# Sort operations of VectorE paced by a beat that GpSimd raises ahead of every second neighbour gather

**Profiler page.** How to read it: one execution, slowest core, us unless ns; L and a number is a source line. 1 busy time by engine, 2 the same in 40 slices (tenths; PEclk the granted TensorE clock), 3 DMA queues, 4 the chain that set the end, 5 groups by cost and what they waited for, 6 DMA issues and landing times.

```text
span 2427.5 us, 31504 instructions
## 1 busy us (share of the span) xinstructions
PE 1805.8 (74%) x8611; PEld 1514.9 (62%) x8611; DVE 1002.9 (41%) x3419; ACT 1014.9 (42%) x3213; POOL 1687.0 (69%) x1684
## 2 busy tenths in 40 slices
PE   1576777877777777775999999989898989860044
PEld 1566667767767766764887777766666766650033
DVE  8555545555555655565520222121212121212275
ACT  5655556656575566403532333322222222220033
POOL 2777777777777777772477777777777777777440
PEclk7555555555555555555579999999998999985577
DMA  8833333333333333344221221221212121211657
GB/s 254 234 94 98 94 96 100 99 97 100 99 99 100 98 98 98 98 118 128 83 62 41 58 57 39 53 57 34 57 34 58 33 58 33 58 42 23 227 189 282
DMA packets 144913, 229.45 MB, mean 95 GB/s; under 512 B 42314, under 2 KB 101465, under 8 KB 144644
## 3 DMA queue, kind: packets, MB, share of 16 engines
q0 software_dynamic: 65856, 112.98, 19.5%
q1 hardware_dynamic: 78916, 114.93, 13.7%
HBM read 166.83 MB, written 60.96 MB: 94 GB/s over the span
## 4 chain that ended last, share of the span: by engine, by line
POOL 64%; issue 20%; PE 6%; DVE 4%; DMA 3%; ACT 2%; POOLq 0%; DVEq 0%; SPq 0%; ACTq 0%
POOL regC L626 31%; POOL grow L652 31%; PE bank L1507 2%; PE bank L1539 1%; ACT regA L681 1%; POOL grow L666 1%; PE bank L1610 1%; PE bank L1530 1%; ACT regB L747 1%; PE bank L1521 1%; DMA regB<-x_d 1%; DMA regC<-x_d,regE 1%; PE bank L1483 0%; DVE iohi L890 0%; DVE regB L1403 0%
## 5 line engine op out<-in xcount | busy, mean ns | idle before, releaser
L626 POOL DMA_INDIRECT regC<-x_d,regE x782 | 814.5, 1042 | 285.7 <-issue 236.9
L652 POOL DMA_INDIRECT grow<-node_d,srt x784 | 760.8, 970 | 239.0 <-issue 239.0
L1507 PE MATMUL bank<-regC 128*128 128x64 f32 x3128 | 667.9, 402 | 312.2 <-DMA regC<-x_d,regE 295.2
L1507 PEld LDWEIGHTS bank<-regC 128*128 128x128 f32 x3128 | 639.9, 311 | 337.2 <-DMA regC<-x_d,regE 311.0
L698 ACT ACTIVATE ol<-iof,sint 128x128 bf16<-128x128 f32 x1024 | 405.3, 396 | 186.9 <-PE bank L1454 169.0
L1561 PE MATMUL bank<-regB,regC 128*128 (+2 forms) x1600 | 394.0, 400 | 63.1 <-ACT ol L791 63.1
L1118 DVE TENSOR_TENSOR regB<-regB,bank 128x128 f32 x782 | 223.9, 286 | 472.1 <-PE bank L1507 466.2
L1561 PEld LDWEIGHTS bank<-regB,regC 128*128 128x128 f32 x1600 | 304.0, 199 | 143.6 <-ACT ol L791 72.2
L1571 PE MATMUL bank<-regC,ol 128*128 128x256 f32 x1568 | 388.0, 391 | 0.5 <-ACT ol L791 0.5
L791 ACT ACTIVATE ol<-bank,b1s 128x256 f32<-128x256 f32 (+1 forms) x400 | 176.8, 476 | 480.3 <-PE bank L1572 470.9
L1571 PEld LDWEIGHTS bank<-regC,ol 128*128 128x128 f32 x1568 | 295.7, 194 | 71.9 <-issue 31.9
(11 more groups left out here) (292 smaller groups left out, 1380.1 us busy)
## 6 DMA issues: line engine op xcount, KB each, us to landing
y_d<-regA SPq DMA_DIRECT2D x49, 512.0 KB, 3.5
regB<-y_d SPq DMA_DIRECT2D x27, 512.0 KB, 6.2
x_d<-regA SPq DMA_DIRECT2D x14, 896.0 KB, 4.1
grow<-node_d,srt POOLq DMA_INDIRECT x784, 2.4
regC<-x_d,regE POOLq DMA_INDIRECT x782
sums_d<-regA SPq DMA_DIRECT2D x32, 384.0 KB, 3.4
regA<-in_x_dram SPq DMA_DIRECT2D x12, 896.0 KB, 11.1
regC<-y_d SPq DMA_DIRECT2D x21, 512.0 KB, 6.6
```

The lines of the kernel that those rows point to most:

```text
L626: pool.indirect_dma_start(rows[:, k % RS, :], None, x1_d, bass.IndirectOffsetOnAxis(ap=step_src[:, k:k + 1], axis=0)).then_inc(s_row[g % R ...
L652: pool.indirect_dma_start(gslot(h)[:, t, :], None, node_d, bass.IndirectOffsetOnAxis(ap=srcu[:, h * HT + t:h * HT + t + 1], axis=0)).then_ ...
L1507: ins = pe.matmul(slot(k)[:, m * WN:(m + 1) * WN], rows[:, k % RS, m * P:(m + 1) * P], onehot[:, k % OS, :], start=True, stop=True)
```

**Old kernel.**

| | us |
|---|---|
| time, median of 3 (lowest to highest) | 2420.39 (2419.28 to 2426.38) |
| the profiled execution: its own time, its span | 2429.27, 2427.5 |
| GpSimd busy in the span | 1687.0 |
| TensorE, VectorE, ScalarE busy | 1805.8, 1002.9, 1014.9 |
| gathers of the first layer (L626), 782 | 814.5 busy, 285.7 idle before them |
| sort operations (L1022, L1024), 306 | 210.0 busy |

**Task.**

```python
# x [6250, 256], 100000 edges (src, dst sorted by dst, edge_weight)
def gnn(x, weight, gamma, beta, edge_weight, src, dst):
    support = x @ make_octonion_mul(weight)
    out = segment_sum(edge_weight[:, None] * support[src], dst, num_segments=N)
    return tanh(batch_norm(out, gamma, beta))
# ffn: a graph attention over 131072 other edges in no order gives the scores,
# by which top-2 of 4 experts are mixed; its edges have to be grouped by target
x = x + gnn(layernorm(x), ...)
x = x + ffn(layernorm(x), ..., edge_index)
```

**Patch.** GpSimd raises a semaphore by one ahead of every second gather (even k). VectorE waits at every even step k, ahead of its accumulate, until the beat of gather k + 12 has been raised; the last twelve steps don't wait. One operation of the sort follows in each even step, as before.

```diff
+    BEHIND = 12
...
-        s_v = sem("s_v")
+        s_v, s_beat = sem("s_v"), sem("s_beat")
...
                 g = k // RG
                 if k % RG == 0 and g >= RB:
                     pool.wait_ge(s_step, k - RS + RG)
+                if k % 2 == 0:
+                    pool.sem_inc(s_beat, 1)
                 pool.indirect_dma_start(rows[:, k % RS, :], None, x1_d,
                                         bass.IndirectOffsetOnAxis(ap=step_src[:, k:k + 1], axis=0)
                                         ).then_inc(s_row[g % RB], 16)
...
                 w = dve.snap(regs[k % HS], min_val=0, max_val=WTOP)
+                if k % 2 == 0 and k + BEHIND < GS:
+                    dve.wait_ge(s_beat, (k + BEHIND) // 2 + 1)
                 dve.wait_ge(s_step, k + 1)
                 dve.wait_ge(s_acc, k + SB)
                 dve.tensor_tensor(acc[:, :, bass.ds(w, WN)], acc[:, :, bass.ds(w, WN)],
```

**Effect.** Run time stayed within half a per cent, up by 0.25%.

| | before | after |
|---|---|---|
| median of 20 runs, us (lowest to highest) | 2419.02 (2416.49 to 2426.38) | 2426.68 (2420.05 to 2431.44) |
| the profiled execution: its own time, its span | 2429.27, 2427.5 | 2426.54, 2423.9 |

The ratio is 1.0025, with a 95% interval of 1.0017 to 1.0033. The change makes the kernel slower by a quarter of a per cent. The two profiled executions stand the other way round, since the one of before is above all 20 timed runs of its kernel; they can't show where the 7.7 us between the medians arose, but they show what the beat does.

What follows compares the result with a forecast made beforehand. The prediction took GpSimd's gathers to bound the gather stage. From 2420 us it took off 55 us of held time and added 16 us for increments and 4 us at the end: 2385 us, range 2345 to 2430.

Steps and rivals of the forecast that it cites:

- GpSimd's gathers bound the stage: Gather stage: 782 gathers run back to back on GpSimd, mean 1.042 us each, while TensorE and VectorE wait for rows.
- A gather is held only if a sort operation runs just behind its start: Gather stage: one begun 0.14 us after a sort operation takes 1.37 us; a sort beginning 0.65 us in costs nothing.
- The beat ties the phase: VectorE's steps: sort begins 0.42 us behind the accumulate, 0.2 to 0.5 us into gather k+12, done before the next start.
- 75% of the 74 us are gained: Gather stage: of some 74 us by which sort operations lengthen the gathers, 55 us is taken as gained.
- The increments cost 0.04 us each, 16 us: GpSimd: 391 added semaphore increments, by estimate 0.04 us each, add 16 us.
- Up to 4 us at the end: End of the gather stage: VectorE ends its steps twelve behind instead of about nine, adding up to 4 us.
- The strongest way to slower: Gather stage: each of 306 sort operations covers a gather's start, 138 us instead of 74, about 2500 us; slower 0.18.

**Why the prediction failed.**

The forecast was 35 us faster and the kernel became 7.7 us slower, 2426.68 us against 2419.02 us. That 2426.68 us lies inside the stated range, 2345 to 2430 us, is owed to the width of the range and not to the working.

**The main cause: the beat never held VectorE.** The change has GpSimd raise a beat (a semaphore) ahead of every second gather, and VectorE wait at step k for the beat of gather k+12, to place its sort operations between two gathers' starts. GpSimd's sequencer handles the increments as it comes to them, while the gathers wait in line behind it. In the trace of the changed kernel the beat of gather k is raised as gather k-13 ends, about 16 us before gather k itself starts. A wait for the beat of gather k+12 therefore ends just as gather k-1 has ended. The accumulate of step k starts 7 to 12 gathers later than that, as its rows have to be gathered and to land first, and are awaited in groups of eight gathers. It began 9.0 us or more after its beat in each of the 385 steps that wait. The held time (what the 782 gathers take above 0.947 us each, nearly all of it behind sort operations) stayed at 71.5 us, against 74.3 us. With the distance raised from 12 to 22 steps alone, 198 waits held, the held time fell to 18.5 us, and the kernel took 2376.4 us against 2423.1 us (ratio 0.9803, 0.9786 to 0.9819). With the distance 24 it was 299 waits, 13.5 us and 2358.9 us against 2418.1 us.

The Trainium skill, "Perfetto Trace Analysis", "DMA Instruction — SWDGE (GPSIMD)", says that the sequencer is free for its next instruction once such a DMA has been pushed into the wait queue. The trace agrees: the sequencer had gone on to an increment thirteen gathers ahead.

Point by point:

- *GpSimd's gathers bound the stage, one takes 0.95 us and 0.30 us of issue, and some 74 us of them is time held by sort operations.* Right. With the distances 22 and 24, 55.8 and 60.8 us of the held time were gone, and the last gather began 56.0 and 61.0 us earlier in the profiles. The whole kernel was 46.7 and 59.2 us faster by the medians; what follows the gathers did not stay quite the same (1315.4 and 1305.5 us in these two profiles, 1313.6 us before), and no run shows why.
- *A gather is held only if a sort operation runs just behind its start.* Right. In the kernel before, the 90 sort operations that began 0 to 0.7 us into a gather cost the next one 0.003 us on average, the 172 that began after 0.9 us cost it 0.40 us. The cost is what the sort operation still runs behind the gather's start, less 0.13 us.
- *The beat ties the phase: the sort begins 0.2 to 0.5 us into gather k+12.* This is the step that failed. I took the increment to happen just ahead of its gather because it stands there in the program; it happens thirteen gathers, about 16 us, earlier, so the wait had always been met and tied nothing. Where a beat does hold, the place was foreseen well: with the distance 22 the sort operations begin 0.29 us into a gather. And the place is what gains, not an even pace: with the same beats awaited directly ahead of the sort operation it began 0.23 us before a gather, cost 0.33 us there, and the kernel took 2420.6 us against 2424.4 us.
- *75% of the 74 us are gained.* With the distance 12 nothing: 2.8 us less held time, within the scatter of single profiles. With 22 it was 55.8 us of 74.3, or 75%; with 24, 60.8 us, or 82%. That the first of these meets the guess is luck, as nothing was worked out for it.
- *The increments cost 0.04 us each, 16 us.* No trace showed this price, and it is wrong: the idle time between gathers is 237.9 us with them and 238.1 us without, and with the increments alone the ratio was 1.0006 (0.9997 to 1.0015), so 3.6 us at most. In the trace each takes the sequencer 0.017 us, and they run there while the gathers behind it keep the engine busy.
- *Up to 4 us at the end.* Nothing: the last accumulate ends 8.2 us after the last gather with and without the change, 8.9 us with the distance 24.
- *The strongest way to slower, 2500 us, with every sort operation on a gather's start.* It named a bad place of the sort operations under a beat that holds, not a beat that comes too early. The nearest run, the sort operation itself waiting for the beat, put 161 of 306 at such a place and took 2420.6 us, as more than half had already stood badly before.

**The 0.25% by which it became slower** is small beside this. With waits of VectorE that can't hold, and no increments, the ratio was 1.0020 (1.0008 to 1.0031), much like the change's 1.0025 (1.0017 to 1.0033). The increments without the waits were on average 4.7 us faster than the waits without the increments. So the loss goes with the 385 waits as such. How they cause it, no trace shows and the cause stays open: the held time of that kernel's one profile was 76.6 us, that of the change 71.5 us, that of before 74.3 us, and the single profiles scatter as widely as the effect.

**What to carry to other kernels.**

A semaphore that an engine raises between queued instructions tells when its sequencer came by, not when the neighbouring instruction runs: before pacing another engine by it, read from a trace how far ahead the sequencer is, and add that to the distance. Count in the same trace how many of the waiting instructions start before the signal that they are to await; then count how often the wait holds, and mistrust a wait whose signal was raised long before; a wait that never holds changes nothing but its own cost. And where two engines disturb each other only at one point of an instruction, the place of the other's work against that point is worth more than its amount: here a shift of 0.5 us, from 0.29 us behind a gather's start to 0.23 us ahead of it, decided 1.8% of the kernel (ratio 0.9803 against 0.9979).

**What the runs showed of the hardware.**

- GpSimd's sequencer ran thirteen indirect gathers ahead of the one executing, in every kernel with a beat and steadily over the stage; from the start of the stage it took about ten beats to get there.
- A sort operation (an elementwise min or max of two 128x512 float32 operands in SBUF, 0.69 us) holds an indirect gather only at its beginning. Behind the 172 of the kernel before that began 0.9 us or more after a gather's start, the next gather was on average 0.40 us longer; those that began 0.2 to 0.7 us into a gather left that gather's own time unchanged (0.001 us on average). The accumulates do not hold it, with one input in SBUF and one in PSUM: in all nine traces 223 gathers began with at least 0.18 us of an accumulate and no sort operation still to run, and none took over 0.01 us longer, where a sort operation with so much left costs 0.05 us and more. The Trainium skill, "SBUF — State Buffer", "Who interferes with whom", says that such an operation with both inputs in SBUF contends with GpSimd's reads only, not with its writes. The traces fit this if a gather reads SBUF only as it starts, as it would its 128 indices; that was not tried. The same section tells of a probe in which `tensor_tensor` did not stall a DMA; here it did, by 0.40 us on average behind those 172 in the kernel before.
- VectorE and the gathers fall into step by themselves for stretches. In the kernel after, sort operations at 651.27, 652.98 and 654.68 us, 1.71 us apart, meet gathers at 651.37, 653.08 and 654.79 us, each 1.40 us long with 0.30 us of issue: a held gather takes as long as two steps of VectorE, so the next one is held too. In the kernel before, 168 gathers took over 1.2 us; the next one did so too behind 85 of these, and behind 82 of the other gathers. More than half of the sort operations fell at such a place without the pacing (172 of 306).
- The distance of the beat acts like a threshold: 32 waits and 2417.5 us with the distance 20, 198 waits and 2376.4 us with 22. It lies where the accumulates stood of themselves, 7 to 12 gathers behind (median 9): the wait ends as gather k+8 starts with 20, and as gather k+10 starts with 22.
